# Start-up of a graph kernel: adjacency loads on one queue, one split moved to VectorE, products for the powers of C as stages of their own

### Which function is being tuned?

```
def _L0_gnn_ref(x, adj_mx, alpha_train, w, d, fc_in_w, fc_in_b, vt):
    x0 = jax.lax.stop_gradient(x)
    h = jnp.einsum('bnd,ed->bne', x, fc_in_w) + fc_in_b
    alph = jax.nn.sigmoid(alpha_train)[:, None]
    d_clamped = jnp.clip(d, 0.0, 1.0)
    w_eff = w * d_clamped @ w.T
    dt = jnp.float32(SPATIAL_SCALE / N_STEPS)          # 1 / 8
    def euler_step(h, _):
        ax = jnp.einsum('nm,bmd->bnd', adj_mx, h)
        f = alph * 0.5 * (ax - h) + h @ w_eff - h + x0
        return (h + dt * f, None)
    h, _ = jax.lax.scan(euler_step, h, None, length=N_STEPS)
    return h
...
x = _layernorm(x + _L0_gnn_ref(x, adj, ...), axis=-1)
x = _layernorm(x + _L1_gnn_ref(x, adj, adj, ...), axis=-1)   # x scaled by row sums, one 896 x 128 product
```

### What does the change do?

The four adjT tiles are all issued by SyncE, w^T between the second and the third. The low part of x of batch 1 is made by VectorE instead of GpSimd. On TensorE, y1 of batch 0 is cut into five steps (yf) and C1, C2, C34, C58 and fc become stages of their own; A2 is cut into its four parts. ORDER is rearranged up to the second softmax stage: wT now stands before the first AT stage.

```
-        ORDER = [("splitx", 0), ("gate",), ("ATd", 0), ("ATd", 1), ("AT", 0), ("ATd", 2), ("AT", 1), ("ATd", 3),
-                 ("wT",), ("AT", 2), ("AT", 3), ("splitx", 1), ("As", 0), ("y1", 0), ("C1",), ("Ah", 0), ("Rsum", 1),
-                 ("As", 1), ("C2",), ("Ah", 1), ("As", 2), ("C34",), ("Rsum", 2), ("y1", 1), ("As", 3), ("Rsum", 3),
-                 ("Ah", 2), ("Rsum", 4), ("Ah", 3), ("A2",), ("C58",), ("Rsum", 5), ("Rsum", 6), ("Rsum", 7), ("RC",),
-                 ("A2e", 0), ("A2e", 1), ("A2e", 2), ("A2e", 3), ("row",), ("RClo",), ("y2", 0), ("nv",),
...
+        ORDER = [("gate",), ("ATd", 0), ("splitx", 0), ("ATd", 1), ("wT",), ("AT", 0), ("yf", 0), ("ATd", 2),
+                 ("AT", 1), ("C1",), ("ATd", 3), ("AT", 2), ("AT", 3), ("splitx", 1), ("yf", 1), ("C2",), ("As", 0),
+                 ("Ah", 0), ("As", 1), ("yf", 2), ("yf", 3), ("Rsum", 1), ("yf", 4), ("C34",), ("Ah", 1), ("As", 2),
+                 ("Rsum", 2), ("Ah", 2), ("y1", 0), ("y1", 1), ("Rsum", 3), ("C58",), ("Rsum", 4), ("Rsum", 5),
+                 ("A2", 0), ("Rsum", 6), ("As", 3), ("Ah", 3), ("Rsum", 7), ("fc",), ("A2", 1), ("A2", 2), ("A2", 3),
+                 ("RC",), ("A2e", 0), ("A2e", 1), ("A2e", 2), ("A2e", 3), ("row",), ("splitxT", 0), ("y2", 0),
...
-            for t in (0, 2, 3):
+            for t in (0, 1):
                 load(t)
             sp.dma_start(wT_in[:, 0, :], wT).then_inc(w_loaded, 16)
+            for t in (2, 3):
+                load(t)
             sp.dma_start(dcol[:, 0:1], dvec.rearrange("(p a) -> p a", a=1)).then_inc(d_loaded, 16)
...
             act.dma_start(x_in[:, 0, :], x_v[:, 0:1, :].squeeze(1)).then_inc(x_loaded[0], 16)
-            act.dma_start(AT[:, 1, :], adjT[:, 1, :]).then_inc(adjT_loaded[1], 16)
...
             def split_x(n):               # GpSimd
-                if n == 0:
+                if n < 2:
                     return
...
             def split_x(n):               # VectorE
-                if n == 0:
-                    dve.wait_ge(xs_high, 1)
-                    v.tensor_tensor(xs[1][:, 0, :, :].rearrange("p t d -> p (t d)"), x_in[:, 0, :],
+                if n < 2:
+                    dve.wait_ge(xs_high, n + 1)
+                    v.tensor_tensor(xs[1][:, n, :, :].rearrange("p t d -> p (t d)"), x_in[:, n, :],
...
-            def power2():
-                for kt in range(NT):
...
-                    if kt == 0:
-                        c58()
-                    if kt == 1:
-                        fc()
+            def power2(kt):
...
-            def y_first():
+            def y_first(step):
...
-                last.then_inc(left_made, 1)
-                c1()
+                if step == NT:
+                    last.then_inc(left_made, 1)
...
-                        if n == 1 and i == 1 and kt == 1:
-                            c2()
                     last.then_inc(left_made, 1)
-                    if n == 1 and i == 1:
-                        c34()
```

More of the change, by code:

```diff
@@ L158, in graph_resnorm_kernel @@
             sem, ("ident_step", "gate_exp", "gate_step", "row_exp", "row_ready", "d_step"))
-        at_ready, at_high, at_low, x0_low = map(
-            sem, ("at_ready", "at_high", "at_low", "x0_low"))
+        at_ready, at_high, at_low, xd_low = map(
+            sem, ("at_ready", "at_high", "at_low", "xd_low"))
         nv_zeroed, nv_high, nv_low, v_zeroed, xts_scaled = map(
@@ L194, in graph_resnorm_kernel @@
         L = G - 1
-        ORDER = [("splitx", 0), ("gate",), ("ATd", 0), ("ATd", 1), ("AT", 0), ("ATd", 2), ("AT", 1), ("ATd", 3),
[6 rows of a table removed]
[L202 to L205, removed]
+        ORDER = [("gate",), ("ATd", 0), ("splitx", 0), ("ATd", 1), ("wT",), ("AT", 0), ("yf", 0), ("ATd", 2),
[7 rows of a table added]
+                 ("R", 1, 0), ("y1", 2), ("splitxT", 2), ("vec", 1), ("R", 1, 1), ("vback", 1), ("soft", 0),
+                 ("splitx", 3), ("y2", 2), ("R", 1, 2), ("softe", 0), ("softn", 0), ("splitx", 4), ("R", 1, 3),
+                 ("splitxT", 3), ("R", 2, 0), ("vec", 2), ("y1", 3), ("vecT",), ("R", 2, 1), ("R", 2, 2), ("y2", 3),
+                 ("soft", 1), ("R", 2, 3), ("y1", 4), ("R", 3, 0), ("softe", 1), ("soft", 2), ("softn", 1),
                  ("splitxT", 4), ("gbias",), ("base", 0), ("R", 3, 1), ("R", 3, 2), ("base", 1), ("R", 3, 3),
@@ L292, in split_done @@
         def split_done(engine, n):
-            engine.wait_ge(xs_low if n else x0_low, max(n, 1))
+            engine.wait_ge(xs_low if n >= 2 else xd_low, n - 1 if n >= 2 else n + 1)
         def run(stages):
@@ L667, in split_x @@
             def split_x(n):
-                if n == 0:
-                    dve.wait_ge(xs_high, 1)
-                    v.tensor_tensor(xs[1][:, 0, :, :].rearrange("p t d -> p (t d)"), x_in[:, 0, :],
-                                    f32(xs[0][:, 0, :, :].rearrange("p t d -> p (t d)")),
-                                    ALU.subtract).then_inc(x0_low, 1)
+                if n < 2:
+                    dve.wait_ge(xs_high, n + 1)
+                    v.tensor_tensor(xs[1][:, n, :, :].rearrange("p t d -> p (t d)"), x_in[:, n, :],
+                                    f32(xs[0][:, n, :, :].rearrange("p t d -> p (t d)")),
+                                    ALU.subtract).then_inc(xd_low, 1)
             def gate():
@@ L1006, in fc @@
                 last.then_inc(q_made, 1)
-            def power2():
-                for kt in range(NT):
[L1010 to L1015, removed]
-                    if kt == 0:
-                        c58()
-                    if kt == 1:
-                        fc()
+            def power2(kt):
+                pe.wait_ge(a_low, kt + 1)
+                for mt in range(NT):
+                    last = three(pe, A2_BANKS[mt], [a[:, kt, mt * P:(mt + 1) * P] for a in As],
+                                 [a[:, kt, :] for a in TA[0]], kt == 0, kt == NT - 1)
+                    if kt == NT - 1:
+                        last.then_inc(p_made, 1)
             def power3(mt):
@@ L1088, in left_free @@
                     pe.wait_ge(left_drained, left_at[stage] - 1)
-            def y_first():
+            def y_first(step):
                 bank = left[left_at[("y1", 0)] % 2][:, :]
[L1093 to L1099, removed]
+                if step == 0:
+                    pe.wait_ge(xs_high, 1)
+                if step < NT:
+                    pe.wait_ge(at_high, step + 1)
+                    pe.matmul(bank, xs[0][:, 0, step, :], TA[0][0][:, step, :], start=step == 0, stop=False)
+                if step:
                     kt = step - 1
                     if kt == 0:
-                        pe.wait_ge(x0_low, 1)
+                        pe.wait_ge(xd_low, 1)
                     pe.matmul(bank, xs[1][:, 0, kt, :], TA[0][0][:, kt, :], start=False, stop=False)
@@ L1111, in stage @@
                     if n == 0 and i == 1:
-                        return y_first()
+                        return
                     split_done(pe, n)
@@ L1193, in mix @@
                 last.then_inc(wide_made, 1)
-            run({"A2": power2, "A3": power3, "vec": vec, "vback": vec_back,
+            run({"C1": c1, "C2": c2, "C34": c34, "C58": c58, "fc": fc, "yf": y_first,
+                 "A2": power2, "A3": power3, "vec": vec, "vback": vec_back,
                  "vecT": vecT, "gbias": bias_part, "soft": soft, "y1": y(1), "y2": y(2), "R": inner,
```

### Where does the old version spend its time?

The page is one execution under the profiler, slowest core; times in us unless marked ns, Lnnn a source line. Parts: engine busy times, 40 slices in busy tenths (PEclk is TensorE's granted clock), DMA queues, the critical chain, the costliest instruction groups (busy, mean ns, idle before and its releaser), DMA issues.

```text
span 406.8 us, 6072 instructions
## 1 busy us (share of the span) xinstructions
PE 391.2 (96%) x2099; PEld 344.1 (85%) x2099; DVE 236.9 (58%) x687; ACT 178.1 (44%) x497; POOL 150.2 (37%) x169
## 2 busy tenths in 40 slices
PE   7999999999999999999999999999999999999980
PEld 3678978799888989998888999988899999999980
DVE  7777444246326667553366754633576575758885
ACT  5625331233525345252433445342354634545564
POOL 2325210424750353423632235415421236423462
PEclk9999999999999999999999999999999999999996
DMA  7800210011010001110300202010000100010101
GB/s 247 268 2 1 77 53 0 18 61 53 0 52 2 1 2 30 50 52 0 105 0 2 77 1 79 27 53 0 2 26 0 34 21 27 0 53 2 41 15 52
DMA packets 16374, 16.11 MB, mean 40 GB/s; under 512 B 1564, under 2 KB 11036, under 8 KB 16344
## 3 DMA queue, kind: packets, MB, share of 16 engines
q1 hardware_dynamic: 16056, 15.20, 12.0%
q10 hardware_dynamic: 288, 0.52, 0.3%
HBM read 11.53 MB, written 4.19 MB: 39 GB/s over the span
## 4 chain that ended last, share of the span: by engine, by line
PE 88%; DVE 6%; ACT 2%; issue 1%; DMA 1%; POOLq 0%; SPq 0%; POOL 0%; ACTq 0%; DVEq 0%
PE left L288 14%; PE left L290 14%; PE left L289 14%; PE right_pair L288 9%; PE right_pair L290 8%; PE right_pair L289 8%; PE wide L288 4%; PE wide L290 4%; PE wide L289 4%; PE tail L290 2%; PE tail L289 2%; PE tail L288 2%; PE turn L1169 1%; DMA Z<-in_adjT 1%; ACT late L545 1%
## 5 line engine op out<-in xcount | busy, mean ns | idle before, releaser
L631 POOL TENSOR_TENSOR adapt<-adapt 128x256 f32<-128x256 f32 x32 | 23.6, 739 | 110.2 <-ACT adapt L521 110.0
L589 POOL TENSOR_TENSOR x_lo<-x_in,x_hi 128x512 fp32r<-128x512 f32 x15 | 19.5, 1301 | 55.7 <-ACT x_hi L458 55.6
L864 DVE TENSOR_TENSOR Z<-right_pair,g_bias 128x128 f32<-128x128 f32 x48 | 13.9, 290 | 32.2 <-ACT Z L481 31.7
L600 POOL TENSOR_TENSOR y0T_lo<-xt_in,y0T_hi 128x512 fp32r<-128x512 f32 x16 | 21.1, 1322 | 29.0 <-ACT y0T_hi L465 29.0
L480 ACT ACTIVATE Z_hi<-right_pair 128x128 fp32r<-128x128 f32 x64 | 17.5, 273 | 30.8 <-PE right_pair L290 30.6
L521 ACT ACTIVATE adapt<-tail,a 128x256 f32<-128x256 f32 x60 | 24.9, 467 | 12.1 <-PE tail L290 12.0
L288 PE MATMUL left<-U_hi,A3T_hi 128*128 128x512 f32 (+1 forms) x80 | 28.3, 354 | 0.0
L606 POOL TENSOR_TENSOR U_lo<-Z,U_hi 128x512 fp32r<-128x512 f32 (+1 forms) x20 | 21.4, 1076 | 18.4 <-ACT U_hi L488 18.4
L288 PE MATMUL left<-Z_hi,A3T_hi 128*128 128x512 f32 (+1 forms) x80 | 28.0, 350 | 0.0
L290 PE MATMUL left<-U_hi,A3T_lo 128*128 128x512 f32 (+1 forms) x80 | 28.0, 350 | 0.0
L290 PE MATMUL left<-Z_hi,A3T_lo 128*128 128x512 f32 (+1 forms) x80 | 28.0, 350 | 0.0
(11 more groups left out here) (261 smaller groups left out, 1197.3 us busy)
## 6 DMA issues: line engine op xcount, KB each, us to landing
xt_in<-in_xT SPq DMA_DIRECT2D x16, 256.0 KB, 3.0
x_in<-in_x SPq DMA_DIRECT2D x15, 256.0 KB, 3.0
out<-late SPq DMA_DIRECT2D x12, 256.0 KB, 2.4
late<-in_adjP SPq DMA_DIRECT2D x4, 256.0 KB, 5.7
out<-late SPq DMA_DIRECT2D x8, 128.0 KB, 1.8
Z<-in_adjT SPq DMA_DIRECT2D x3, 256.0 KB, 4.9
x_in<-in_x ACTq DMA_DIRECT2D x1, 256.0 KB, 2.9
Z<-in_adjT ACTq DMA_DIRECT2D x1, 256.0 KB, 4.8
```

What stands on the lines that cost most here:

```text
L589: nc.gpsimd.tensor_tensor(xs[1][:, n % 2, :, :].rearrange("p t d -> p (t d)"), x_in[:, n % GB, :], f32(xs[0][:, n % 2, :, :].rearrange("p ...
L600: nc.gpsimd.tensor_tensor(yT[0][1][:, n % 2, :], xt_in[:, n % GB, :], f32(yT[0][0][:, n % 2, :]), ALU.subtract).then_inc(xts_low, 1)
L631: nc.gpsimd.tensor_tensor(parts[:, 0, :, :], parts[:, 0, :, :], parts[:, 1, :, :], ALU.add).then_inc(adapt_sum, 1)
```

### How long did it take before?

| | before |
|---|---|
| time, median of 3 | 408.79 us |
| profiled execution: time, span | 408.72 us, 406.8 us |
| TensorE busy | 391.2 us (96%) |
| VectorE, ScalarE, GpSimd busy | 236.9, 178.1, 150.2 us |
| TensorE busy in 6 to 8, 8 to 10, 10 to 12 us | 1.13, 1.83, 0.94 us of 2.00 each |
| TensorE busy in 12 to 14, 27 to 41 us | 2.00, 14.00 us (all) |
| granted TensorE clock from 0 to 41 us | 1.00 |
| spacing of 128x512 products in a row | 0.23 us |

### What was expected?

TensorE was taken to bound the kernel, busy 391.2 of 406.8 us. A start-up gain of 0.75 us, less a later d, ScalarE's copy of C1 and 0.2 us for fc, left about 0.4: 408.4 us, range 407.5 to 409.3.

### Did it help?

The kernel needs nearly the same time, 0.35% more.

| | before | changed |
|---|---|---|
| time, median of 7 | 408.61 us (408.39 to 409.03) | 409.79 us (409.50 to 411.26) |
| ratio to before, 95% interval | | 1.0035 (1.0022 to 1.0048) |
| profiled execution: time, span | 408.72, 406.8 us | 409.81, 408.0 us |
| TensorE busy | 391.2 us | 392.6 us |
| mean granted TensorE clock, profiled execution | 0.992 | 0.989 |

Slower by 1.2 us, outside the range that was given.

The account below looks back on a forecast made before the run.

Parts of the forecast that it names:

- the unlikely case: TensorE start-up, strongest way to a slower kernel: stands behind C1, first stage half undone, 409.7 us; slower at all: chance 0.24.
- a d later than 9 us: Load of d in the start-up: landing after 9 us, a condition of the way to 409.7 us.
- an fc wait: fc products on TensorE: waiting 0.6 us more, part of the way to 409.7 us.
- Landing of d: Load of d, needed to prepare w: landing at 8.1 us, one more issue of 0.43 us ahead of it.
- a later d: Load of d in the start-up: 0 to 0.4 us later, taking some of the 0.75 us gain.
- the end of the first stage at 12.4 us: TensorE, batch 0: splits start at 8.9, end at 11.8, two more products end at 12.4 us, C1 and C2 done.
- waits for ScalarE: ScalarE in the start-up: its copy of C1 ahead of its third tile takes some of the gain, no separate size.
- The forecast for the start-up: First stage of batch 0: 12.4 us plus 1.4 us gives 13.8 against 14.57, a gain of 0.75 us.
- six products that before stood ahead of the end of C2: Products of batch 1 on TensorE, ahead of C2's end before the change: add 1.4 us to the 12.4 us.
- Contention of VectorE and GpSimd: Last two tile splits, 2.30 us beside GpSimd's split of x of batch 1: moving that to VectorE removes about 1.1 us.
- The fc products: fc on TensorE: waits for ScalarE's copy of C5 to C8, which stands behind seven other jobs; 0.2 us.

### Why was the prediction wrong?

**Main cause: the slow clock behind an idle stretch.** TensorE takes its instructions in order, and the change puts C1, the first product for the powers of C, behind the first product of y1 of batch 0: the high part of the second adjacency tile was ready at 7.91 us, but its product ran at 9.76, behind C1. C1 needs w scaled by d, and d landed at 8.60 us. So TensorE stood idle for 2.36 us, and after that its granted clock was 0.50 (1.2 instead of 2.4 GHz) from 10 to about 13.4 us: products that take 0.23 us took 0.43. With two products of zeros in the idle stretch, and C1 starting at 9.27 instead of 9.41 us, the clock stayed at 1.00, the work from C1 to C34 (the product for C3 and C4 behind the first stage) took 3.66 us instead of 5.11, and the time fell from 409.79 us to 409.06, 1.0004 of before. With C1 alone moved ahead in the kernel before, the clock fell in the same way and the kernel took 410.53 us, 1.8 us more than before. In the changed kernel C1's place is not the only reason for the idle stretch: the preparation of w stands ahead of the tile splits on VectorE as well, so that the first low part of a tile was ready only at 9.95 us. What that order costs without C1's new place was not tested.

The Trainium skill says of this on the page "TensorE: Matmul & The Clock Gate" (Part 1: The HAM clock gate) that the clock is gated by TensorE's own recent activity and has two states, 1.2 and 2.4 GHz. The trace agrees on both: the levels are 0.50 and 1.00, the fall follows an idle stretch of 2.36 us, and the extra products kept it off.

**The wait for C1 as such: seen, but as the unlikely case.** The prediction named "TensorE stands behind C1 with half the first stage undone" as the way to a slower kernel and gave it 409.7 us, close to what came. But it built that figure from a d later than 9 us and an fc wait, not from the clock. In the changed kernel fc did not wait at all, and d came at 8.60. The figure was near by luck, for the wrong reason.

**Landing of d: mis-sized by 0.5 us.** The prediction put it at 8.1 us, as in the kernel before; it named the one further issue ahead of it (0.43 us) and a later d (0 to 0.4 us), but the time of 12.4 us that it summed from there holds neither. The load of d was issued 0.46 us later and took 5.06 us instead of 5.0: 8.60 us. With d issued behind the first adjacency tile C1 started at 8.34 instead of 9.41 us, the idle stretch was 0.98 us, the clock stayed at 1.00, and the kernel took 408.06 us, 0.9982 of before (0.9973 to 0.9991). So in the changed kernel the late load of d stands behind both, the wait and the fall of the clock.

**The step that failed: the end of the first stage at 12.4 us, with every product at full speed.** The prediction let this stage, y1 of batch 0, end two products behind VectorE's last tile split (the low part of an adjacency tile), which it put at 11.8 us, with C1 and C2 done by then; and it held that the end of the kernel could move only by what the start-up gains or loses in idle time, and by new waits. The effect of an idle stretch on the clock of the products behind it was put at nothing. The last split ended at 12.47 us, 0.65 later than summed: 0.47 from the later start (9.37 us instead of 8.9) and about 0.2 from waits for ScalarE, which the prediction had named without a figure. But the splits no longer set the end: C2 and eleven products of y1 stood behind C1, and TensorE worked on them without a gap until 14.68 us. That is 2.3 us later than 12.4: 1.45 is the slow clock, 0.5 the later d, and the remaining 0.3 is put down, as the rest of the sum, to the longer queue behind C1. The forecast for the start-up was a gain of 0.75 us; the same comparison with the measured 14.68 (and 1.4 us for six products that before stood ahead of the end of C2, which came at 14.57) gives a loss of 1.5, and y2 of batch 0 did start 1.52 us later than before (33.97 against 32.45). The page before gave a sign: its idle stretches in this region were 1.13 us at most, and the change made one of 2.36.

**Contention of VectorE and GpSimd: right.** The forecast was 1.1 us for taking x of batch 1 off GpSimd. Alone, in the kernel before, that edit gave 407.67 us, 1.10 us less, with the two last tile splits at 1.28 us instead of 2.30. The Trainium skill states on the page "SBUF — State Buffer" (SBUF: two separate sides) that the port pair which VectorE and GpSimd share "is an exclusive lock", held for a whole instruction, also for a VectorE operation with two SBUF inputs against a GpSimd operation that reads SBUF. The trace agrees: each split reads two tiles, and the one that began at 10.00 us, within GpSimd's subtraction of two tiles (9.85 to 11.22), took 1.77 us, where the others took 0.69. In the changed kernel this gain is there too, the splits take 1.39 us for two, and it is spent behind d.

**The fc products: 0.2 us forecast, nothing in the changed kernel, 0.4 to 0.6 with the clock held.** They stand ahead of three quarters of A2 instead of two and need ScalarE's copy of C5 to C8. In the changed kernel the slow products delayed TensorE until the copy was done (at 20.82 us; fc started at 21.61), so no wait showed. With the clock held TensorE waited 0.43 us there, and with fc moved one part of A2 later as well the kernel took 408.27 us, 0.29 us under before where it had been 0.29 over: 0.58 us. That is why holding the clock, 1.45 us at the place itself, gave only 0.73 us at the end.

**The account.** Forecast: about -0.4 us; measured: +1.18 us. The held clock alone brings it to +0.29, and with the fc wait removed as well it is -0.29 (the 95% intervals of these two include no change); d early, with the fc wait left in, gives -0.71. The 0.89 us from the clock and the 0.58 us from fc add up to 1.47, the 1.45 us that the slow clock had cost at its place.

### What carries over to other kernels?

Before putting a small early product ahead of a stage on an in-order engine, find the load that it needs in the end: half a kilobyte of d, issued behind the large tiles, held up everything. Count an idle stretch of TensorE twice, as lost time and as a risk for the clock of the products behind it; read the granted clock by stage, since busy shares do not show it. And undo a change part by part: here one part alone gained 1.1 us where the whole lost 1.2.

### What did the runs show of the hardware that was not expected?

- Idle stretches of 2.36 and 2.01 us, after a start-up with few products, were followed by a granted clock of 0.50; stretches of 1.13 us (the kernel before), 0.98 (d issued early) and 1.36 (two products of zeros and fc later, the stretch lying behind the extra products) were not. The runs do not separate the length of the stretch from how little work lay ahead of it. The fall came only after work had resumed: at about 10.0 us, with C1 at 9.41, and at about 11.0 us, with C1 at 9.57.
- Of nine executions of the kernel before with C1 moved ahead, eight took 410.28 to 411.69 us and one 408.81 us, as long as the kernel before; the likely reason is that the clock did not fall in that one, but no trace of it shows this. The changed kernel, too, spread over 1.76 us (409.50 to 411.26), the kernel before over 0.64.
- A load of 0.5 KB took 5.1 us to land behind the four tiles, and 3.4 us from its place behind the first of them.
- One VectorE subtraction of two tiles took 1.77 us instead of 0.69 beside a GpSimd subtraction of 1.37 us; without the latter the kernel took 1.10 us less.
